# Six kept blocks a group, a finer tail of layer 2, and u times D on ScalarE

**Profiler page.** One profiled execution on the slowest core, in us unless ns is written; L12 is line 12 of the kernel. 1 busy time (PEld: TensorE's weight loads), 2 busy tenths in 40 slices (PEclk: granted clock), 3 DMA queues, 4 the chain that ended last, 5 costly groups with the idle time before them and its releaser, 6 DMA issues.

```text
span 3060.5 us, 37076 instructions
## 1 busy us (share of the span) xinstructions
PE 2897.6 (95%) x12240; PEld 1666.1 (54%) x12240; DVE 2731.5 (89%) x2307; ACT 2424.1 (79%) x2709; POOL 1316.3 (43%) x1096
## 2 busy tenths in 40 slices
PE   4999999999999999999999999999999999999865
PEld 3755555555555555555555555555555555555422
DVE  7999999999999999999204999999999999999988
ACT  5899999999999999999545776667667777667642
POOL 2501111110111111011101777778777777777755
PEclk7999999999999999999999999999999999999978
DMA  7488888888888888888566787878887878788531
GB/s 234 149 261 251 253 242 262 253 254 259 249 251 247 259 253 251 264 249 260 162 195 247 289 305 280 313 292 289 297 301 279 299 284 311 290 295 292 218 115 68
DMA packets 311604, 774.31 MB, mean 253 GB/s; under 512 B 15161, under 2 KB 49474, under 8 KB 275906
## 3 DMA queue, kind: packets, MB, share of 16 engines
q1 hardware_dynamic: 311490, 772.93, 76.6%
HBM read 684.79 MB, written 88.08 MB: 253 GB/s over the span
## 4 chain that ended last, share of the span: by engine, by line
POOL 30%; issue 22%; PE 17%; ACT 16%; DVE 12%; DMA 1%; SPq 1%; POOLq 1%; ACTq 0%; DVEq 0%
POOL y L973 17%; POOL hc L981 10%; PE ps_layer L625 7%; ACT edge L408 5%; ACT edge L414 5%; DVE edge L508 5%; PE ps_layer L613 4%; PE ps_layer L1349 3%; ACT edge L395 3%; DVE adj_slot L478 3%; ACT edge L402 3%; DVE stage L488 2%; PE ps_layer L1329 1%; DVE edge L494 1%; POOL state L983 1%
## 5 line engine op out<-in xcount | busy, mean ns | idle before, releaser
L625 PE MATMUL ps_layer<-edge,msg 128*128 128x512 f32 x2048 | 920.2, 592 | 1.4 <-DVE msg L471 1.4
L1349 PE MATMUL ps_layer<-whole,h 128*128 128x512 f32 x1448 | 667.2, 594 | 0.0
L973 POOL TENSOR_TENSOR y<-y,hc 128x1024 f32<-128x1024 f32 x224 | 528.8, 2361 | 287.2 <-DVE hc L1286 287.1
L508 DVE SCALAR_TENSOR_TENSOR edge<-edge 128x2048 f32<-128x2048 f32 x256 | 601.0, 2348 | 56.0 <-ACT edge L414 56.0
L1277 DVE TENSOR_TENSOR_SCAN hs<-da,state,ps_layer 128x512 f32<-128x512 f32 x512 | 625.4, 1262 | 5.5 <-DVE ps_layer L1262 3.6
L613 PE MATMUL ps_layer<-ident,adj_slot 128*128 128x128 f32 x4096 | 527.0, 280 | 81.5 <-ACT edge L408 41.2
L613 PEld LDWEIGHTS ps_layer<-ident,adj_slot 128*128 128x128 f32 x4096 | 463.3, 143 | 253.1 <-ACT edge L408 133.9
L1165 ACT ACTIVATE whole<-ps_layer 128x512 f32<-128x512 f32 x724 | 390.7, 591 | 257.3 <-PE ps_layer L1329 257.0
L625 PEld LDWEIGHTS ps_layer<-edge,msg 128*128 128x128 f32 x2048 | 369.7, 190 | 372.2 <-issue 370.6
L395 ACT ACTIVATE edge<-edge 128x2048 f32<-128x2048 f32 x256 | 491.2, 1919 | 1.6 <-DVE edge L508 1.6
L414 ACT ACTIVATE edge<-edge 128x2048 f32<-128x2048 f32 x256 | 489.6, 1913 | 2.4
(11 more groups left out here) (114 smaller groups left out, 2400.1 us busy)
## 6 DMA issues: line engine op xcount, KB each, us to landing
adj_slot<-in_adj_dram SPq DMA_DIRECT2D x437, 1024.0 KB, 7.0
bc_sb<-bc_rows SPq DMA_DIRECT2D x128, 1024.0 KB, 7.5
rows_turned<-stage SPq DMA_DIRECT2D x75, 1024.0 KB, 8.9
adj_slot<-rows_turned SPq DMA_DIRECT2D x75, 1024.0 KB, 10.3
x_both<-in_x_dram SPq DMA_DIRECT2D x16, 256.0 KB, 6.3
out_dram<-x_both SPq DMA_DIRECT2D x16, 256.0 KB, 6.5
og<-out_dram SPq DMA_DIRECT2D x16, 256.0 KB, 8.6
out_dram<-og SPq DMA_DIRECT2D x16, 256.0 KB, 9.7
```

What stands on the lines that cost most here:

```text
L508: nc.vector.scalar_tensor_tensor(out=e, in0=e, scalar=2.0, in1=e, op0=ALU.subtract, op1=ALU.mult).then_inc(expo_done, 1)
L625: ins = nc.tensor.matmul(acc, msg[:, j, :], edge[:, k % EDGES, b * GR:(b + 1) * GR], start=(j == 0), stop=(j == N // P - 1))
L973: nc.gpsimd.tensor_tensor(v, v, hc[:, k % 2], ALU.add).then_inc(y_added, 1)
L1349: ins = nc.tensor.matmul(acc, h2[:, c * JB + b, :], rows, start=first, stop=last)
```

**Starting point.**

| what | value |
|---|---|
| median time | 3064.95 us |
| the profiled execution: its time, its span | 3062.24 us, 3060.5 us |
| busy over the span | PE 95%, DVE 89%, ACT 79%, POOL 43% |
| 400 to 1200 us (layer 1), busy of 800 us | PE 773.2, DVE 763.3, ACT 790.4 |
| 1800 to 2700 us (layer 2), busy of 900 us | PE 893.7, DVE 868.0, ACT 635.8, POOL 694.9 |
| 2950 to 3061 us (tail), busy of 111 us | PE 63.2, DVE 89.7, ACT 31.5, POOL 57.5 |
| 1800 to 2700 us: GpSimd's u times D (L1031) | 27.4 us in 22 instructions |
| 1800 to 2700 us: the wait of the weight load of L1386 for VectorE's u (L1232) | 11.0 us in 11 times |
| whole span: transposes of layer 2 (L1329) | 378.4 us for 2896, 16 a step |
| 1800 to 2700 us: VectorE's times C (L1286) | 127.9 us for 165, mean 775 ns |

**Task.**

```python
# layer 1: N = 8192 rows, D = 128
h = relu(layernorm(x))
msg = h @ W + B
w = where(adj < 1, exp(-(1 / adj - 1) ** 2 / 0.5), 0)      # 8192 x 8192
x = x + w @ msg
# layer 2
h = relu(layernorm(x))
h = relu(adj @ h @ gcn_w + gcn_b)
h = layernorm(h) * ln_g + ln_b
xc, z = split(h @ w_in)
u = silu(conv4(xc))                  # 256 channels
dt, B, C = softplus(...u...), u @ w_B, u @ w_C
hst = exp(dt * A) * hst + dt * B * u # 16 states a channel, a scan along the 8192 rows
y = (sum over states of hst * C + u * D_skip) * silu(z)
x = x + y @ w_out
```

**Change tried.**

- Six steps of a group are kept, 1, 4, 6, 9, 12 and 14, in place of five. In layer 2 the columns are walked from the second on, so the kept blocks come at steps 0, 3, 5, 8, 11, 13.
- u times D, with which y begins, is made by ScalarE at step 12.
- In the tail, y with u times D in it goes into the PSUM sum first, by a product with the identity; GpSimd does its times C by halves, each after its own scan; and VectorE gates straight out of PSUM in one instruction where it had two, after the first scan of the next group rather than before it.

```diff
--- before.py
+++ after.py
@@ -55,10 +55,8 @@
 RATES = 4
 BANK = 512
 LN_EXP = "natural_log_exp_and_others"
-KEEP = 3
-KEPT = 2
 OUT = 5
-KEPT_STEPS = tuple(range(KEPT, K, KEEP))
+KEPT_STEPS = (1, 4, 6, 9, 12, 14)
 RAWS = len(KEPT_STEPS)
 STAGED = (len(KEPT_STEPS[0::2]), len(KEPT_STEPS[1::2]))
 
@@ -82,7 +80,7 @@
 
 def column(g, k):
 
-    return k if isinstance(g, int) and g == 0 else (k + KEPT) % K
+    return k if isinstance(g, int) and g == 0 else (k + KEPT_STEPS[0]) % K
 
 
 def plain2_no(g, k):
@@ -304,9 +302,9 @@
                 if k == ROWS_AT + 2:
                     keep_rows(g - 1)
                 if k - OUT in KEPT_STEPS:
-                    keep_raw(g, (k - OUT) // KEEP)
+                    keep_raw(g, KEPT_STEPS.index(k - OUT))
                 if K + k - OUT in KEPT_STEPS and not (isinstance(g, int) and g == 1):
-                    keep_raw(g - 1, (K + k - OUT) // KEEP)
+                    keep_raw(g - 1, KEPT_STEPS.index(K + k - OUT))
 
         group(1)
         with sp.Fori(2, G) as g:
@@ -314,7 +312,7 @@
         fetch_rows(G - 1)
         for step in KEPT_STEPS:
             if step + OUT >= K:
-                keep_raw(G - 1, step // KEEP)
+                keep_raw(G - 1, KEPT_STEPS.index(step))
 
     def keep_last_rows(sp):
         sp.wait_ge(x1_ready, G)
@@ -480,7 +478,7 @@
 
         def mask_raw(g, k):
             c, n = K * g + k, raw_no(g, k)
-            q = k // KEEP
+            q = KEPT_STEPS.index(k)
 
             dve.wait_ge(raw_kept[q % 2], 16 * (STAGED[q % 2] * (g - 1) + q // 2 + 1))
             for s in range(2):
@@ -859,7 +857,6 @@
     y_added = sem("y_added")
     state_kept = sem("state_kept")
     y_gated = sem("y_gated")
-    y_summed = sem("y_summed")
     out_ps = sem("out_ps")
     og_ready = sem("og_ready")
     x1g_here = sem("x1g_here")
@@ -897,7 +894,7 @@
         def spread(g, par, quad):
 
             if tail(g) and (g > G or quad > 1):
-                after(sp, tail_ready, K * (g - G) + QUAD * (quad - 1))
+                after(sp, tail_ready, H * (K * (g - G) + QUAD * (quad - 1)))
             else:
                 after(sp, hc_ready, K * (g - 2) + QUAD * (quad - 1))
                 after(sp, pool_hc, K * (g - 2) + QUAD * (quad - 1))
@@ -922,7 +919,7 @@
                     if not isinstance(g, int) and c == 0:
                         sp.sem_inc(slot_free, 1)
                     if raw(g, c):
-                        sp.dma_start(kept_rows[k % SLOTS], rows_turned[g, c // KEEP]
+                        sp.dma_start(kept_rows[k % SLOTS], rows_turned[g, KEPT_STEPS.index(c)]
                                      ).then_inc(adj_here[k % SLOTS], 16)
                     else:
                         sp.dma_start(adj_slot[:, k % SLOTS], adj_v[g, :, :, c * CW:(c + 1) * CW]
@@ -985,13 +982,14 @@
         def tail_item(g, k):
 
             m = K * (g - 2) + k
-            pool.wait_ge(scanned, H * (m + 1))
             pool.wait_ge(*loaded(g, k))
 
             pool.wait_ge(mm_done, K * G)
             pool.wait_ge(y_added, m - 1)
-            nc.gpsimd.tensor_tensor(tail_hc[:, k % 2], hs[:, k % 2],
-                                    row_of(k, 1), ALU.mult).then_inc(tail_ready, 1)
+            for h in range(H):
+                pool.wait_ge(scanned, H * m + h + 1)
+                nc.gpsimd.tensor_tensor(tail_hc[:, k % 2, h], hs[:, k % 2, h], half_row(k), ALU.mult
+                                        ).then_inc(tail_ready, 1)
             nc.gpsimd.tensor_copy(state[:, k, :], hs[:, k % 2, :, GR - 1]).then_inc(state_kept, 1)
 
         def body(g, par):
@@ -1023,14 +1021,6 @@
                     pool.wait_ge(y_added, K * (g - 2))
                     pool.wait_ge(sz_ready, g - 2)
                     nc.gpsimd.tensor_tensor(v, v, sz[:, 1 - par], ALU.mult).then_inc(y_gated, 1)
-                if k == 12 and prep_in(g):
-
-                    pool.wait_ge(u_ready, g)
-                    after(pool, out_ps, g - 2)
-                    for h in range(H):
-                        nc.gpsimd.tensor_tensor(y[:, 1 - par, h, :], u[:, h, :],
-                                                d_sb[:, h:h + 1].to_broadcast([P, GR]), ALU.mult
-                                                ).then_inc(y_start, 1)
 
         ones3 = one[:, 0:1].rearrange("p (a b) -> p a b", a=1).to_broadcast([P, H, HIST])
         pool.wait_ge(params, 16 * PARAMS)
@@ -1118,6 +1108,12 @@
             if k == 11:
                 invert(0, 4, g, sig_z)
                 invert(1, 4, g, sig_z)
+            if k == 12:
+                act.wait_ge(u_ready, g)
+                after(act, out_ps, g - 2)
+                for h in range(H):
+                    nc.scalar.activation(y[:, 1 - par, h, :], u[:, h, :], ACT.Identity, scale=d_sb[:, h:h + 1]
+                                         ).then_inc(y_start, 1)
             if k in (12, 13):
                 h = k - 12
                 act.wait_ge(dt_ps, H * (g - 1) + h + 1)
@@ -1268,7 +1264,7 @@
             after(dve, state_kept, m - 1)
             last_g, last_k = (g, k - 2) if k > 1 else (g - 1, K + k - 2)
             if tail(last_g):
-                dve.wait_ge(tail_ready, K * (last_g - G) + last_k + 1)
+                dve.wait_ge(tail_ready, H * (K * (last_g - G) + last_k + 1))
             elif items_in(last_g):
                 dve.wait_ge(hc_ready, m - 1)
             dve.wait_ge(dbu_ready, m + 1)
@@ -1287,14 +1283,6 @@
 
         def body(g, par):
             for k in range(K):
-                if k == 0 and final_in(g) and tail(g - 1):
-
-                    v = y[:, 1 - par]
-                    dve.wait_ge(y_added, K * (g - 2))
-                    dve.wait_ge(y_start, H * (g - 2))
-                    nc.vector.tensor_tensor(v, v, y_sum, ALU.add).then_inc(y_summed, 1)
-                    dve.wait_ge(y_summed, g - G)
-                    nc.vector.tensor_tensor(v, v, sz[:, 1 - par], ALU.mult).then_inc(y_gated, 1)
                 if k == FINAL_AT + 1 and final_in(g):
                     dve.wait_ge(out_ps, g - 2)
                     dve.wait_ge(x1g_here, 16 * (g - 2))
@@ -1302,6 +1290,9 @@
                                             ALU.add).then_inc(og_ready, 1)
                 if items_in(g):
                     scan(g, k)
+                if k == items_in(g) and final_in(g) and tail(g - 1):
+                    dve.wait_ge(y_added, K * (g - 2))
+                    nc.vector.tensor_tensor(y[:, 1 - par], y_sum, sz[:, 1 - par], ALU.mult).then_inc(y_gated, 1)
                 if items_in(g) and k + 1 < K:
                     feed(g, k + 1)
                 if prep_in(g):
@@ -1397,13 +1388,17 @@
         def add_item(g, k):
 
             m = K * (g - 2) + k
-            pe.wait_ge(tail_ready, K * (g - G) + k + 1)
-            if k == 0 and g > G:
-
-                pe.wait_ge(y_summed, g - G)
+            if k == 0:
+                pe.wait_ge(y_start, H * (g - 1))
+                if g > G:
+
+                    pe.wait_ge(y_gated, g - 2)
+                for h in range(H):
+                    nc.tensor.matmul(y_sum[:, h, :], ident[:, :], y[:, g % 2, h, :], start=True, stop=False)
             for h in range(H):
+                pe.wait_ge(tail_ready, H * (K * (g - G) + k) + h + 1)
                 ins = nc.tensor.matmul(y_sum[:, h, :], ident[:, :], tail_hc[:, k % 2, h, :],
-                                       start=(k == 0), stop=(k == K - 1))
+                                       start=False, stop=(k == K - 1))
             ins.then_inc(y_added, 1)
 
         def final(g, par):
```

**Effect.** The kernel now needs 0.62% less time.

| | before | after |
|---|---|---|
| median (4 runs each) | 3064.52 us (3062.36 to 3065.69) | 3044.86 us (3043.50 to 3047.55) |
| ratio | | 0.9938, 95% interval 0.9925 to 0.9951 |
| the profiled execution: its time, its span | 3062.24, 3060.5 us | 3047.55, 3045.8 us |

The kernel is 19.7 us faster. Marks on VectorE cut both traces into stages: the copy of a group's sum in layer 1 (once a group), and the instruction that writes dt in layer 2 (once a group). Start times are subtracted, so an entry is a length in us.

A forecast was written before the change was run, and what follows sets the result against it. The prediction took VectorE as the bound in layer 2 and the tail, ScalarE in layer 1. Layer 1 +3, group without items -2, u times D -6 and tail -9 gave -14 us: about 3051 us, range 3037 to 3064.

The forecast's parts named there:

- VectorE sets layer 2, and TensorE's saved transposes become waiting: Layer 2: VectorE, busy 868 of 900 us, is the bound; nearly all of TensorE's 2.1 us saved a group becomes waiting.
- Only the group without items gains, 2 us: Layer 2, group 1, which has no items: it alone gains the 2 us of transposes that the sixth kept block saves.
- Layer 1 loses 3 us: Layer 1: copies barely fit VectorE's idle time; ScalarE's mask wait rises from 0.6 to about 0.9 us a group; 3 us lost.
- its logarithm in one piece saves 0.13 us: Layer 1, ScalarE: the sixth kept block's logarithm, made in one piece, saves 0.13 us, partly offsetting the longer mask wait.
- u times D leaves GpSimd: 0.4 us a group, 6 us: Layer 2: VectorE's times C just behind falls from 1.13 to about 0.69 us, saving 6 us over 15 groups.
- The tail: 9 us: Tail, on VectorE: savings at the gate between the last two groups and at the end, together 9 us.
- The two terms named: Tail: later one-instruction gating saves 5 plus 1.2 us; half-size times C, one product and the addition gone save 3 us.
- The way to the slower side: Layer 1: kept steps two apart stall ScalarE 1.5 us more a group, 22 us instead of 3; time 3070 us.

**Why the prediction was right, and which terms were not.**

The forecast was 3051 us, in a range of 3037 to 3064 us, by the sum 3 - 2 - 6 - 9 = -14 us; the kernel came to 3044.86 us from 3064.52 us, -19.7 us. The main cause of the gain is that VectorE, which set layer 2 and its tail, is no longer held up by GpSimd and by the gate. Moving u times D to ScalarE is worth 12.7 us alone on the kernel before (10.5 us as the last part), and the finer tail 12.1 to 13.9 us. The sixth kept block cost 6.7 to 8.5 us, so without it the kernel took 3036.41 us. That the total came so near is in part luck: the kept block's cost, u times D and the tail were each priced too low.

- *VectorE sets layer 2, and TensorE's saved transposes become waiting.* Right. With u times D on GpSimd a full group took 87.79 us with five kept blocks and 87.77 us with six; with u times D on ScalarE it took 86.77 us with five and 87.00 us with six, and TensorE's waiting from 1900 to 2850 us went from 0.2 to 14.1 us. But TensorE is close behind: with five blocks and u times D on ScalarE it hardly waits, so 86.77 us is its own limit, 1.0 us below the group of before. In the kernel before it was busy 894 of 900 us, 87.2 us a group, without being the limit.
- *Only the group without items gains, 2 us.* The size was good, the "only" was not: from layer 1's last sum to the first dt the kernel gained 1.8 us (163.85 to 162.09 us), but the first group with items gained another 2.0 us (85.20 us with five blocks, 83.20 us with six), since VectorE has 7 us less work there than in a full group. The one behind it lost 0.3 us.
- *Layer 1 loses 3 us.* Mis-sized. It loses 0.48 us in each of the steady groups (6.7 us in 14), and some 1.5 us around them, about 8 us (layer 1's last sum was taken at 1502.9 and 1503.5 us in two other kernels with six kept blocks, at 1493.7 to 1495.1 us in the four with five). The copies did fit into VectorE's idle time, as said. The step that failed is "its logarithm in one piece saves 0.13 us": a kept step costs ScalarE 5.56 to 6.28 us, 5.76 us in the mean, where a plain one mostly costs 5.41 us (5.48 us in the mean), since the reciprocal must wait for the end of the logarithm just ahead (1.94 us from start to start, where two logarithms by halves let the next one start after 1.80 us) and since the logarithm starts 0.2 us late in the mean behind VectorE's mask, most of it in small waits without a row or in waits of 0.7 us.
- *u times D leaves GpSimd: 0.4 us a group, 6 us.* Right mechanism, half the size. With u times D moved alone a full group fell by 0.93 us, from 87.79 to 86.86 us. The forecast looked at the times C alone; the larger victim stood a few rows further on, VectorE's instruction that writes sig on the way to dt, 2.32 us where 1.23 us is its length. Both together are 1.5 us a group; 0.56 us of it went to a new wait of sig for ScalarE, of which the forecast had said that it has room. At the other place tried for the work nothing was won: with u times D two steps earlier on GpSimd, sig was short again, other instructions were long instead, and the time was that of before (3064.19 against 3063.97 us).
- *The tail: 9 us.* The two terms named were good: 5.8 us at the first gate (forecast 6.2) and 2.2 us at the end (forecast 3). The end fell short since the last products ran at a granted clock of 0.50: from the last scan to the end it took 14.4 us before, 12.2 us after, and 10.75 us in the new kernel with five blocks, whose last products ran at 1.00. What was missing is a third term of 5.9 us in the last group that still has a preparation: GpSimd's times C by halves ends about 1 us earlier, and VectorE's instructions that write sz, sig and u, stretched to 2.23 us behind it, are back at 1.30 us, as are three more places, 5.6 us in all. With the old tail put back alone that group was 85.75 us again instead of 79.91 us.
- *The way to the slower side*, ScalarE stalling 1.5 us more a group in layer 1, did not come: 0.48 us.

The Trainium skill, "SBUF — State Buffer", section "Who interferes with whom", states that a VectorE instruction with two SBUF inputs contends with a GpSimd instruction that reads SBUF; its section "Summary: rules for kernel authors" adds that the second one to issue is blocked until the first has finished. The trace agrees: sig began 0.04 us behind GpSimd's 1.28 us instruction and took 1.09 us longer than its 1.23 us; the scans, whose two streams lie one in SBUF and one in PSUM, took 1.24 to 1.28 us each in every one of the 512.

What stays open: a full group is 0.23 us shorter with five kept blocks than with six, u times D being on ScalarE in both (0.12 us with the old tail). So VectorE is slower with six blocks than it need be. The wait of sig for ScalarE is part of it (6.9 us in 11 times against 4.5 us in 10, from 1900 to 2850 us); whether the place of u times D on ScalarE, a kept step with five blocks and a plain one with six, is the reason was not tried.

**What to carry to other kernels.**

Compare the length of every instruction of the bounding engine with that of its like in the same trace: one of 2.32 us where the same shape takes 1.23 us elsewhere was a hidden wait here, and no wait list named it. Where GpSimd and VectorE both read SBUF, work taken off GpSimd can shorten VectorE, while moving it two steps along GpSimd's order only moved the stretch. An engine at 99% busy need not be the bound, and it may be the next one, 1 us behind; judge a saving by what the engine waits for and by whether another engine's rows stand back to back, and price a step on an in-order engine by the distance between starts of whole steps, not by the lengths of its instructions.

**What the runs showed of the hardware.**

- VectorE's instructions with two SBUF inputs were lengthened by what is left of a GpSimd instruction that began before them, by up to 1.1 us here; it went the other way too: GpSimd's copy of two columns took 1.19 us behind sig where it took 0.19 us otherwise.
- The granted clock of TensorE fell between two short bursts at the very end of after: it was 1.00 from 3020 to 3032 us, where TensorE was busy 6.5 of 12 us, and 0.50 from 3036 to 3039 us, that is 1.2 GHz, and the last four product records took 3.78 us. The last four of the new kernel with five blocks, at a clock of 1.00, took 2.35 us with a short wait between the second and the third, and those of the kernel before, at 1.00, 1.98 us in one piece. All these kernels changed between the two levels several times in the tail. The timelines of after, of the new kernel with five blocks, and of before:

```profile
3026.75 2.35 PE L1400 MATMUL ps_layer<-whole,ident 128*128 128x512 f32 x4 [1.67 <-POOL whole L991]
...
3035.14 3.78 PE L1400 MATMUL ps_layer<-whole,ident 128*128 128x512 f32 x4 [0.72 <-POOL whole L991]
```

```profile
3023.93 2.35 PE L1400 MATMUL ps_layer<-whole,ident 128*128 128x512 f32 x4 [2.02 <-POOL whole L991]
```

```profile
3049.76 1.98 PE L1405 MATMUL ps_layer<-whole,ident 128*128 128x512 f32 x4 [2.03 <-POOL whole L993]
```
